# Layer-norm sums of the K/V stage taken from TensorE to GpSimd and VectorE

## The diff under test

The sums of tiles 1 to 7 leave TensorE. GpSimd adds the 16 chunks of x into `stA` (f32), with 15 additions, each behind a semaphore of the one before, in the same instruction stream as the loads of x; VectorE reduces each four chunks of squares and adds them up in `accs`. `moments` becomes two products with a matrix of 1/2048. Tile 0 keeps the old way. The squares of K go to a buffer of their own, `k_norm` comes one V part earlier, the normalisation of the own tokens (`own_ln`) one tile later and beside K, and the router's weights are loaded later, since their buffer serves VectorE as `part`.

```diff
...
         rs_t = [WA.al(f'rs{i}', [128, CK], F32) for i in range(2)]
         bvr_sb = WA.al('bvr', [128, 512], F32)
         dg_sb = WA.al('dg', [128, CK], F32)
-
+        accs = WA.al('accs', [128, CK], F32)
+
+        ksq_v, ksq_x = V_sb[:, 24 * 512:28 * 512], xr[0][:, 4096:6144]
         rbA = [V_sb[:, 28 * 512 + j * 1024:28 * 512 + (j + 1) * 1024] for j in range(2)]
 
         WC = Arena(nc, SB_WORK, SB_GLB, 'wc')
...
             return S[f'dXr{(j - 2) % 3}'], 16 * ((j - 2) // 3 + 1)
 
         def n_sq(j, p):
-            if j == 0:
-                return p
-            if j == 1:
-                return 4 + p
-            return 5 * j - 1 if p == 0 else 5 * j + p
-
-        def n_ksq(j):
-            return 8 if j == 0 else 39 if j == LASTK else 5 * j + 5
+            return 4 * j + p
+
+        def ksq(j):
+            return ksq_v if j < 6 else ksq_x
 
         def ln_rows(j):
             return rs_t[j % 2]
...
                 n = n_sq(j, p)
                 e.wait_ge(S['sq_sc'], n + 1)
                 e.wait_ge(*x_sem(j, p))
-                if p == 0 and j:
-                    e.wait_ge(S['rs'], 3 * j)
                 buf = sqr[n % 2]
                 for r in range(2):
                     for g in range(4):
...
                 i.then_inc(S[f'sq_free{n % 2}'], 1)
 
             def moments(j):
-                e.wait_ge(S['stA'], j + 1)
                 if j:
                     e.wait_ge(S['k_max'], j)
-                else:
+                    e.wait_ge(S['rs'], 3 * j)
+                    e.wait_ge(S['px'], 15 * j)
+                    mm(mn_b[:, 0:CK], inv_sb, stA, True, True)
+                    e.wait_ge(S['pa'], 3 * j)
+                    mm(st_b[:, 0:CK], inv_sb, accs, True, True).then_inc(S['mom_pe'], 1)
+                else:
+                    e.wait_ge(S['stA'], 1)
                     e.wait_ge(S['dCon'], d_consts)
-                mm(mn_b[:, 0:CK], selm_sb, stA, True, True)
-                mm(st_b[:, 0:CK], selq_sb, stA, True, True).then_inc(S['mom_pe'], 1)
+                    mm(mn_b[:, 0:CK], selm_sb, stA, True, True)
+                    mm(st_b[:, 0:CK], selq_sb, stA, True, True).then_inc(S['mom_pe'], 1)
 
             def k_norm(j):
-                n = n_ksq(j)
-                e.wait_ge(S['sq_sc'], n + 1)
+                e.wait_ge(S['ksq'], j + 1)
                 if j < 2:
                     e.wait_ge(S['rb'], j + 1)
                 for kv in range(NKV):
                     i = mm(mn_b[32 * kv:32 * kv + 32, 0:CK], onb_sb[:, 0:32],
-                           sqr[n % 2][:, kv * CK:(kv + 1) * CK], True, True)
-                i.then_inc(S[f'sq_free{n % 2}'], 1)
+                           ksq(j)[:, kv * CK:(kv + 1) * CK], True, True)
+                i.then_inc(S['kn_pe'], 1)
 
             def v_mm(j, sub):
                 n = j * 4 + sub
...
                             moments(j)
                 for sub in range(4):
                     v_mm(j, sub)
-                    if j < LASTK:
-                        sums(j + 1, sub)
-                    if j and sub == 1:
+                    if j and sub == 0:
                         k_norm(j)
 
             def q_mm(g, half, lo, hi):
...
                     e.scalar_tensor_tensor(rbA[j][:, CK:2 * CK], mn_b[:, 0:CK], -1.0, rs, op0=ALU.mult, op1=ALU.mult)
                     e.tensor_copy(rbA[j][:, 0:CK], rs).then_inc(S['rb'], 1)
 
+            def sq_sum(j, p):
+                n = n_sq(j, p)
+                e.wait_ge(S['sq_sc'], n + 1)
+                sv = sqr[n % 2].rearrange('p (c n) -> p n c', c=4)
+                if p == 0:
+                    e.wait_ge(S['mom_pe'], j)
+                    e.reduce_sum(accs, sv, axis=AXX).then_inc(S['ps'], 1)
+                else:
+                    if p > 1:
+                        e.wait_ge(S['pa'], 3 * (j - 1) + p - 1)
+                    e.reduce_sum(part, sv, axis=AXX).then_inc(S['ps'], 1)
+                    e.wait_ge(S['ps'], n - 3)
+                    e.tensor_tensor(accs, accs, part, op=ALU.add).then_inc(S['pa'], 1)
+
             def k_out(j, kv):
                 e.wait_ge(S['k_pe'], 4 * j + kv + 1)
                 e.wait_ge(S['rs'], 3 * j + 3)
                 e.tensor_mul(c_k[kv][:, 0:CK], c_k[kv][:, 0:CK], ln_rows(j)).then_inc(S['k_mul'], 1)
 
             def k_norm(j):
-                n = n_ksq(j)
-                e.wait_ge(S[f'sq_free{n % 2}'], n // 2 + 1)
+                e.wait_ge(S['kn_pe'], j + 1)
                 e.reduce_max(kmx[:, j:j + 1], mn_b[:, 0:CK], axis=AXX).then_inc(S['k_max'], 1)
 
             def v_out(j, sub):
...
                 if j:
                     for kv in range(NKV):
                         if kv == 0:
-                            stats_row(j)
                             variance(j)
                             own_rows(j)
                         else:
                             k_out(j, kv - 1)
+                        if 2 <= j <= 3:
+                            own_ln(j - 2, kv)
+                        if kv == NKV - 1 and j < LASTK:
+                            sq_sum(j + 1, 0)
                     k_out(j, NKV - 1)
                     std_column(j)
                 for sub in range(4):
-                    if 1 <= j <= 2:
-                        own_ln(j - 1, sub)
                     v_out(j, sub)
+                    if j == 0:
+                        sq_sum(1, sub)
+                    elif j < LASTK and sub < 3:
+                        sq_sum(j + 1, sub + 1)
                     if j == 0 and sub < 2:
                         k_out(0, 2 * sub)
                         k_out(0, 2 * sub + 1)
-                    if sub == (1 if j else 3):
+                    if sub == (0 if j else 3):
                         k_norm(j)
 
             def q_evac(g, half):
...
 
             def squares(j, p):
                 n = n_sq(j, p)
-                if n >= 2:
+                if 2 <= n < 6:
                     e.wait_ge(S[f'sq_free{n % 2}'], n // 2)
+                elif n >= 6:
+                    e.wait_ge(S['ps'], n - 5)
                 e.wait_ge(*x_sem(j, p))
                 act(sqr[n % 2].rearrange('p (c n) -> p c n', c=4), x_view(j)[:, 4 * p:4 * p + 4, :],
                     AF.Square).then_inc(S['sq_sc'], 1)
...
                 act(rs, rs, AF.Exp, scale=-0.5).then_inc(S['rs'], 1)
 
             def k_out(j, kv):
-                n = n_ksq(j)
                 ks = K_sb[:, kv * S_ + j * CK: kv * S_ + (j + 1) * CK]
                 e.wait_ge(S['k_mul'], 4 * j + kv + 1)
                 e.wait_ge(S['dCon'], d_consts)
                 act(ks, c_k[kv][:, 0:CK], AF.Identity, bias=bk_sb[:, kv:kv + 1]).then_inc(S['k_out'], 1)
                 e.wait_ge(S['k_out'], 4 * j + kv + 1)
-                e.wait_ge(S[f'sq_free{n % 2}'], n // 2)
-                i = act(sqr[n % 2][:, kv * CK:(kv + 1) * CK], ks, AF.Square)
+                if j:
+                    e.wait_ge(S['kn_pe'], j)
+                if j == 6:
+                    e.wait_ge(S['v_pe'], 24)
+                i = act(ksq(j)[:, kv * CK:(kv + 1) * CK], ks, AF.Square)
                 if kv == NKV - 1:
-                    i.then_inc(S['sq_sc'], 1)
+                    i.then_inc(S['ksq'], 1)
 
             for p in range(4):
                 squares(0, p)
...
             load_x(3)
             e.wait_ge(S['dXr1'], 16)
             load_x(4)
-            for j in range(5, NCK):
-                e.wait_ge(S['v_pe'], 4 * (j - 3) + 4)
-                load_x(j)
+            for j in range(1, NCK):
+                e.wait_ge(*x_sem(j, 3))
+                e.wait_ge(S['mom_pe'], j)
+                xv = x_view(j)
+                e.tensor_tensor(stA, xv[:, 0, :], xv[:, 1, :], op=ALU.add).then_inc(S['px'], 1)
+                for c in range(2, NCH):
+                    e.wait_ge(S['px'], 15 * (j - 1) + c - 1)
+                    e.tensor_tensor(stA, stA, xv[:, c, :], op=ALU.add).then_inc(S['px'], 1)
+                if 2 <= j <= 4:
+                    e.wait_ge(S['v_pe'], 4 * j + 4)
+                    load_x(j + 3)
             def load_wo(oc):
                 e.dma_start(out=wo_t[oc], in_=wo_h[oc]).then_inc(S[f'dO{oc // 2}'], 16)
 
...
         @blk.sync
         def _(e):
             e.dma_start(out=onb_sb, in_=c_onb).then_inc(S['dC0'], 16)
-            for dst, src in ((selm_sb, c_selm), (selq_sb, c_selq), (bk_sb, bk_h), (idb_sb, c_idb)):
+            for dst, src in ((selm_sb, c_selm), (selq_sb, c_selq), (bk_sb, bk_h), (idb_sb, c_idb), (inv_sb, c_inv)):
                 e.dma_start(out=dst, in_=src).then_inc(S['dCon'], 16)
             e.wait_ge(S['dX03'], 16)
             e.dma_start(out=bvr_sb, in_=bv_h).then_inc(S['dBv'], 16)
             e.wait_ge(S['dXr0'], 16)
-            for dst, src in ((ocf_sb, c_ocf), (wgt_sb, wgt_h), (onf_sb, c_onf), (sel4_sb, c_sel4),
+            for dst, src in ((ocf_sb, c_ocf), (onf_sb, c_onf), (sel4_sb, c_sel4),
                              (sel8_sb, c_sel8), (exps_sb, c_exp), (tri_sb, c_tri),
```

(11 more changed lines are left out.)

## The program it belongs to

```python
def _layernorm(x, axis=-1, eps=1e-5):
    m = jnp.mean(x, axis=axis, keepdims=True)
    v = jnp.var(x, axis=axis, keepdims=True)
    return (x - m) / jnp.sqrt(v + eps)
...
B, S, H = 2, 4096, 2048              # shapes of x in this run
h = _layernorm(x)
k = (h @ wk + bk).reshape(B, S, 4, 128)
v = (h @ wv + bv).reshape(B, S, 4, 128)
```

## Baseline

| What | Before |
|---|---|
| median time | 2361.76 us |
| profiled execution: its time, span of its slowest core | 2366.66 us, 2365.1 us |
| TensorE matmul busy | 2316.6 us (98%) |
| VectorE, ScalarE, GpSimd busy | 839.6, 594.3, 78.2 us |
| chain that ended last: TensorE's share | 94% |

### Profiler output for the unedited kernel

How to read it: one execution, slowest core, us unless ns; L and a number is a source line. 1 busy time by engine, 2 the same in 40 slices (tenths; PEclk the granted TensorE clock), 3 DMA queues, 4 the chain that set the end, 5 groups by cost and what they waited for, 6 DMA issues and landing times.

```text
span 2365.1 us, 32045 instructions; the slowest of 8 cores (2357.0 to 2365.1 us)
## 1 busy us (share of the span) xinstructions
PE 2316.6 (98%) x11320; PEld 1019.8 (43%) x11320; DVE 839.6 (36%) x1506; ACT 594.3 (25%) x756; POOL 78.2 (3%) x148
## 2 busy tenths in 40 slices
PE   5999999999999999999999999999999999999999
PEld 2344444444434443444444444444444444444444
DVE  2542246666662434333333331111333333333101
ACT  1444347777773321111111110000111111110000
POOL 1000000000000000000000000000000000000000
PEclk9999999999999999999999999999999999999999
DMA  9724111223344831442244328775422443235872
GB/s 154 112 36 72 19 28 44 57 49 65 73 82 125 196 85 35 85 76 50 46 85 85 57 39 164 162 171 113 75 51 45 85 85 57 49 60 98 179 159 86
DMA packets 58679, 200.64 MB, mean 85 GB/s; under 512 B 10008, under 2 KB 14488, under 8 KB 50336
## 3 DMA queue, kind: packets, MB, share of 16 engines
q0 software_dynamic: 23808, 139.99, 35.3%
q1 hardware_dynamic: 34720, 58.61, 7.6%
HBM read 313.13 MB, written 25.43 MB: 143 GB/s over the span
## 4 chain that ended last, share of the span: by engine, by line
PE 94%; DMA 3%; DVE 1%; issue 1%; ACT 1%; DVEq 0%; SPq 0%; POOL 0%; ACTq 0%; POOLq 0%
PE pq L348 94%; DMA pp_xlnown<-x_tiles 1%; DMA out_d<-dx_stg 1%; DMA wkv_wk<-wk_h 0%; DMA wkv_wv<-wv_h 0%; DMA dx_stg<-y_d 0%; DVE wkv_wv L875 0%; ACT wc_p L1318 0%; DVE dp_d L1211 0%; DVE dv_xln L1145 0%; DVE dp_c L1211 0%; DVE xg_x L1248 0%; ACT dl_m L1318 0%; ACT dp_c L1318 0%; DVE dx_stg L1284 0%
## 5 line engine op out<-in xcount | busy, mean ns | idle before, releaser
L348 PE MATMUL pq<-dv_xln,dw_wsl 128*128 128x512 bf16 x3584 | 810.1, 379 | 0.1
L348 PEld LDWEIGHTS pq<-dv_xln,dw_wsl 128*128 128x128 bf16 x3584 | 350.1, 98 | 424.4 <-issue 3.5
L1318 ACT ACTIVATE ds_s<-pq 128x512 bf16<-128x512 f32 x224 | 122.2, 595 | 1133.5 <-PE pq L348 1133.5
L348 PE MATMUL pq<-dx_x2s,dw_wsl 128*128 128x512 bf16 x1792 | 392.1, 380 | 3.9 <-DVE dx_stg L1284 2.4
L1318 ACT ACTIVATE wc_p<-pq,gl_nb 128x1024 bf16<-128x1024 f32 (+4 forms) x288 | 296.4, 1042 | 96.5 <-PE pq L348 93.9
L1253 DVE TENSOR_TENSOR ds_x<-ds_s,pq 128x512 bf16<-128x512 bf16 x108 | 74.3, 688 | 645.8 <-PE pq L348 632.4
L348 PEld LDWEIGHTS pq<-dx_x2s,dw_wsl 128*128 128x128 bf16 x1792 | 175.2, 98 | 218.1 <-issue 9.4
L348 PE MATMUL pq<-wc_p,pp_V 128*128 128x512 bf16 (+3 forms) x576 | 160.7, 361 | 2.7 <-DVE wc_p L1012 1.8
L1284 DVE TENSOR_TENSOR dx_stg<-pq,dx_stg 128x512 f32<-128x512 f32 x64 | 42.0, 688 | 337.0 <-PE pq L348 276.7
L348 PE MATMUL pq<-dp_c,dw_wsl 128*128 128x512 bf16 x512 | 149.5, 379 | 1.7 <-DVE dp_d L1211 1.7
L348 PE MATMUL pq<-pp_xlnown,wc_wq 128*128 128x512 bf16 x512 | 145.3, 379 | 0.0
(11 more groups left out here) (165 smaller groups left out, 1561.5 us busy)
## 6 DMA issues: line engine op xcount, KB each, us to landing
dw_wsl<-w_h POOLq DMA_DIRECT2D x56, 1216.0 KB, 10.6
dw_wsl<-w2b_h POOLq DMA_DIRECT2D x16, 960.0 KB, 10.6
dw_wsl<-w2a_h POOLq DMA_DIRECT2D x16, 896.0 KB, 10.0
wa_xr<-x_tiles POOLq DMA_DIRECT2D x6, 2048.0 KB, 16.0
wc_wq<-wq_h POOLq DMA_DIRECT2D x16, 512.0 KB, 6.6
wo_w<-wo_h POOLq DMA_DIRECT2D x16, 512.0 KB, 5.9
dw_ev<-xo_oc SPq DMA_DIRECT2D x32, 256.0 KB, 7.0
xres_d<-dw_ev SPq DMA_DIRECT2D x32, 256.0 KB, 5.4
```

Of the source, the lines that this page charges most:

```text
L348: return e.matmul(out, w, x, start=start, stop=stop, skip_group_check=True)
L1318: return e.activation(out=out, in_=src, func=func, **kw)
```

## Expected

The prediction took TensorE, never resting in the K/V stage, as the bound: 78 us of stalls less 18 us saved is 60 us more, plus a little for coming back from rest, giving 2423 us, between 2392 and 2448.

## On the chip

The edit cost 4.3% of the run time.

The changed kernel took 2463.64 us (median of 4 runs, 2461.05 to 2469.48) beside 2361.76: a ratio of 1.0434 (95% interval 1.0417 to 1.045), 102 us slower, and outside the predicted range. All ratios here leave disturbed runs out, so they can differ a little from the quotient of the medians.

The account below looks back on a forecast made before the run.

Parts of the forecast that it names:

- The way: The predicted direction for the whole kernel: slower, chance 0.94, against same 0.02 and faster 0.04.
- the main cause: K/V stage: GpSimd's 15 chained additions stand behind loads of x that wait, so TensorE stalls for the moments.
- The stall term: K/V stage: TensorE waits for GpSimd's additions four times, about 60t, t one addition at 1.3 us: 78 us.
- the first wait: Tile 1: additions stand behind the load at 92.16 us, moments wanted at 85.42 or 2.6 earlier; stall 10 + 15t.
- the others: Tiles 3, 4, 5: additions stand behind the load waiting for the previous tile's last V part; 15t - 3 each.
- VectorE's own extra sums fit its idle time: K/V stage: the sums VectorE takes over were claimed to fit its idle time; no size was given.
- a little for TensorE coming back from rest: TensorE after its stalls: a small addition to the 60 us of net loss, with no size stated.
- the forecast saving of 18: K/V stage: 28 calls of summing matmuls leave TensorE, 0.64 us each, 18 us saved.

## Looking back

### Why the prediction was wrong

It said 2423 us, between 2392 and 2448, and almost surely slower. The way was right, the main cause was right, the size was not: the kernel took 2463.6 us, a ratio of 1.0434 (1.0417 to 1.045).

**The main cause: where the additions stand in GpSimd's stream.** GpSimd executes loads and additions in order. The additions of tile 1 came behind a load that waits for tile 3 to land, those of tiles 3, 4 and 5 behind loads that wait for the last V part of the tile before, though the data of these tiles was already there: GpSimd sat idle for 44 us, issued the load at 179.59 us and began to add tile 3 at 180.18. TensorE waited for GpSimd four times, 25.4 and three times 17.4 us, 77.5 us in all. With the same operations, only the additions put ahead of those loads, all four waits were gone and the kernel took 2395.3 us, where the kernel before took 2362.7 (ratio 1.0135): some 70 of the 102 us. With the sums of x on GpSimd in their first order, and the sums of squares back on TensorE, it still took 2453.4 us (ratio 1.040).

**The stall term held, in part by luck.** The prediction forecast TensorE's waits for the additions as 60 times the price of one addition, at 1.3 us, so 78 us; they measured 77.5. One addition took 1.16 us and came every 1.29 us (15 in 19.4 us, from 91.92 to 111.33), against 0.69 us for VectorE's product of the same width. The 1.3 us was an estimate that no row had priced, and the parts of the sum were off both ways: the first wait was forecast at 29.5 us and was 25.4, since TensorE came to it some 3 us later than assumed, the others at 16.5 us and were 17.4. The Trainium skill (GPSIMD Engine Reference, Engine selection) has about twice VectorE's time for two-input work; the trace shows 1.16 / 0.69 = 1.7 times, and 1.9 by the 1.29 us from one addition to the next.

**The step that failed: "VectorE's own extra sums fit its idle time".** Nothing was priced there, and it cost some 20 us of waits. A reduction of four chunks of squares took 3.68 us, 28 of them 103 us, and the additions behind them 17 us. Busy time fits on average, but VectorE is also in order: scalings of K, evictions of V and the sums themselves came late. In tile 2 the scaling of the last K head stood behind the normalisation of the own tokens (below) and a reduction of 3.60 us, and TensorE waited 5.3 us for what hung on it. In all TensorE waited 21.9 us for the squares of K (ScalarE makes them from the scaled K, and TensorE adds them up in `k_norm`), for VectorE's sums and for the evictions of V and K. With the sums of squares put back on TensorE, 1.7 us of these waits were left. With VectorE's half alone, and GpSimd only loading as before, the kernel took 2396.5 us (ratio 1.0144), part of it a wait of 9.9 us that only that kernel has. The Trainium skill (VectorE: DVE Perf Modes, Rules for kernel authors) calls `tensor_reduce` the slowest of VectorE's operations; the trace agrees for these reductions of 2048 elements, which no other operation of VectorE in this stage reached, and not for those of 512 elements, which took 0.69 us like the product.

**The second: "a little for TensorE coming back from rest".** The forecast of 2423 us leaves about 1 us for it; it was 14.6 us. The granted clock was 0.77 to 0.90 in six busy stretches after the waits. The moment products after a rest of 17 us took twice their usual time, at a granted clock of 0.50, which is 1.2 GHz.

**A step not seen: the normalisation of the own tokens.** The change moved this work of VectorE beside K, ahead of the scaling of the last K head. The place alone cost little: with the sums of squares back on TensorE and the additions in their first order, TensorE waited 1.3 us in tile 2 and 0.4 us in tile 3 for the squares of K. It cost much as soon as something else was put beside it. With VectorE's reduction there, as in the changed kernel, the two waits were 5.3 and 4.4 us. With the sums of squares on TensorE and the additions ahead of the loads, so that they ran beside the normalisation and slowed it, they were 6.4 us each, and the kernel took 2381.6 us (ratio 1.0077). With both, in the changed kernel with its additions ahead of the loads, they were 10.5 us each: the two costs add up (in tile 2, 1.3 and 4.0 for the reduction and 5.1 for the additions are 10.4). With the normalisation back between the V parts, the additions ahead of the loads and the sums of squares on TensorE, the kernel took 2367.7 us, where the kernel before took 2364.3 (ratio 1.001), and those waits were gone.

**The sum.** 77.5 us on GpSimd, 21.9 on VectorE and ScalarE and 14.6 of clock, less the forecast saving of 18, are 96 of the 99.1 us by which the stage grew on core 0; the last 3 are not assigned. The terms aren't independent: putting the additions in order ended the waits for GpSimd, but lengthened those two waits for the squares of K from 9.7 to 21 us.

**The saving was real, but only as a whole.** Without the summing matmuls two V parts took 7.1 us, so 3.5 each; with them one took 4.1. From tile 6 to tile 7, where TensorE waited for VectorE alone, the pitch of a tile was 32.2 us before and after, so it was given back there. And half of the matmuls saves next to nothing: with the sums of squares alone, or those of x alone, on TensorE a V part still took 4.10 us.

What wasn't tried is the whole change with all of its orders mended, so whether VectorE could hold the sums of squares at no cost is open.

### What to carry to other kernels

Work that is moved to an idle engine takes its place in that engine's program order: read what stands ahead of it there, and whether that waits for the very stage that the new work feeds. Price each new operation on the engine that gets it, from a row, and place it against the next handoff that the busy engine waits for, rather than against a share of idle time. When a wait is added to TensorE, add the lowered clock after it.

### What the runs showed of the hardware

- GpSimd's additions and VectorE's bf16 products and sums from SBUF slow each other. The own tokens' operations took 1.22 us without additions beside them and 1.57 to 2.17 us with them, an addition beside them a median of 1.95 us instead of 1.15. The Trainium skill (SBUF — State Buffer, Who interferes with whom) says that a `tensor_tensor` with both inputs in SBUF contends with GpSimd's reads, and that `tensor_reduce` does not; the trace agrees on both, since the reductions of four chunks took 3.60 to 3.76 us with additions beside them or without.
- Matmuls into different column groups run side by side: four of them behind a V part cost as much as eight in twice as many groups, 0.64 us (4.10 less 3.46).
- Reading four chunks across, a sum of 2048 bf16 elements to 512 took 3.68 us on VectorE, where the centring of the weights, an elementwise operation over 2048 elements, took 2.28 us; sums of neighbouring f32 elements, 512 to 4, took 0.69 us. Whether that is the order of reading was not tried.
